# Normalising two groups one stage early, ahead of the experts and ahead of the second cross attention, and reordering the start of the perceiver

## The chip, the core and the metric

The kernel runs on one core of a Trainium2 chip. The metric is the time of one execution on the device in microseconds (us). TensorE (PE in the profile) does the matmuls and transposes, VectorE (DVE) and ScalarE (ACT) work on SBUF and PSUM, GpSimd (POOL) works on SBUF, and SyncE (SP) issues the DMAs. TensorE's clock is granted at one of two levels, 1.2 or 2.4 GHz; the profile gives it as a share of the higher one, so 0.50 is the lower level.

## What is computed

Eight layers act in turn on x, 32 sequences of 128 tokens with 128 features, each with a gate and a residual, and each on a freshly normalised x:

```python
x = x + jnp.tanh(g_xattn[0]) * _L0_xattn_ref(_layernorm(x, axis=-1), ctx_768, ...)   # cosine
x = x + jnp.tanh(g_ffn[0]) * _L0_ffn_ref(_layernorm(x, axis=-1), ...)                # soft MoE
x = x + jnp.tanh(g_xattn[1]) * _L1_xattn_ref(_layernorm(x, axis=-1), ctx_768, ...)   # attention
x = x + jnp.tanh(g_ffn[1]) * _L1_ffn_ref(_layernorm(x, axis=-1), ...)                # experts
x = x + jnp.tanh(g_xattn[2]) * _L2_xattn_ref(ctx_768, _layernorm(x, axis=-1), mask, ...)  # perceiver
x = x + jnp.tanh(g_ffn[2]) * _L2_ffn_ref(_layernorm(x, axis=-1), ...)                # top-2 experts
x = x + jnp.tanh(g_xattn[3]) * _L3_xattn_ref(_layernorm(x, axis=-1), ctx_768, ...)   # attention
x = x + jnp.tanh(g_ffn[3]) * _L3_ffn_ref(_layernorm(x, axis=-1), ...)                # selected gelu
```

`_layernorm` subtracts the mean over the 128 features and divides by sqrt(variance + 1e-5). The change concerns where in time this normalisation is done for the sixth and the seventh layer, and the beginning of the fifth.

## The kernel before

x stays in SBUF (`x_resident`, 128 tokens on the partitions, 32 sequences by 128 features each). A **group** is 4 sequences (512 tokens); there are 8 groups. Each layer is one stage, a block in which each of the five engines runs its own instruction list in order, and the lists meet through semaphores. `end_layer` ends a stage: it clears the stage's semaphores, and a barrier lets no engine go on until all have come. So at a stage's start nothing of it is in flight, unless it was loaded earlier (`hold`, `load_ahead`) or belongs to a `Norm` that was `begun_before` and is taken over (`take_over`), as the last stage does with `norm7`.

`Norm` normalises a group in five steps: `vector_stats` on VectorE (4 BN_STATS on L142, 4 BN_AGGR on L146), `gpsimd_rstd` on GpSimd (add eps on L152, power -0.5 on L155), `vector_normalise` on VectorE (4 TENSOR_SCALAR on L162, from SBUF to SBUF), `tensor_turn` on TensorE (4 transposes, L173) and a copy by ScalarE into `xT`.

**The perceiver** (`layer4_perceiver`) runs in slots t = -4 to 8. In slot t VectorE takes the statistics of group t+4 (latents, then the context that SyncE loaded on L1760), normalises group t+3, and handles scores of group t, outputs of group t-1. Four slots thus fill the pipeline. SyncE first issues six small loads (`vecs`: gains and shifts of the norms, L219), then one context load per group. GpSimd first clears the latent half of the mask (MEMSET of 128x4096, L1764), waits in `bias.gpsimd_start` until VectorE has gated the output bias (L193), and then goes through the slots: roots of the mean squares (L1770, L1774), rstd of the latents (L1779), rstd of the context (L152, L155), the bias added to x (L203). In slot -3 VectorE waits for the `vecs`, makes `q_gain` (L1863) and the gated bias (L193) and then normalises the first group (L162). At the stage's end, in slot 7, it does `mask_scores(7, 1)`, `normalise_outputs(6)` (L1845), `update(6)` (L1855), and in slot 8 `invert_sums(7)` (L1840), `normalise_outputs(7)`, `update(7)`. TensorE's `weigh(7, 0)` (L2024) waits for `update(6)`.

**The top-2 experts** (`layer5_experts`): SyncE loads the router `gw`, then `b1` and `w1` (512 KB), then `b2` and `w2`, then the next stage's weights. VectorE takes statistics and normalises all eight groups. TensorE does `tensor_turn(0)`, waits for the router and for `w1`, then for each g `tensor_turn(g)`, `route(g-1)` and three expert matmuls `expand` (L1407). After the top-2 choice a loop runs over 64 units m = 8g + e: TensorE's `mix(m)` (8 matmuls on L1441, into one of three banks), which waits until the adds of unit m-3 are done, and VectorE's four adds of unit m (L1396); at the first unit of a group VectorE also adds the bias (L1383). x of group g is final after unit 8g + 7.

**The second cross attention** (`layer6_attention`): VectorE normalises groups 0 and 1, TensorE turns group 0 and then projects q, k and v (24 tiles, L1005 and L1008), for which the first context load (L823) has to be there.

## Time and profile before

| | |
|---|---|
| time of three executions | 2225.99, 2230.44, 2232.36 us; median 2230.44 |
| the profiled execution | 2237.18 us, of it 2235.4 in the span of the trace |
| mean granted clock of TensorE | 0.931 |
| busy share | PE 89%, DVE 71%, ACT 56%, POOL 36% |
| stages touched, from the span's start | perceiver 1357.4 to 1546.7; top-2 experts 1547.6 to 1704.3; second cross attention 1705.2 to 2183 |

How to read the rows further down. A row of the timeline gives start, duration (both us from the span's start), engine, line, operation, out<-in, shapes, the count of merged instructions, and in square brackets how long the engine had been idle before it and what released it. A row of busy times by stretch gives from:to, its length, then the busy time and count of PE, PEld (weight loads), DVE, ACT and POOL, then the granted clock, the DMA share and GB/s. A row of DMA issues gives out<-in, the queue, the count, the size and the time from issue to landing. TensorE is the engine that is busy almost all the time, so a microsecond counts where TensorE stands idle: at the stages' starts and ends.

### The profile page before, as it was taken

To read this page: it belongs to the slowest core of one execution; us is meant where nothing else is said; L and a number is where in the kernel's file an instruction comes from. 1 tells how busy PE (TensorE), PEld (TensorE's weight loads), DVE (VectorE), ACT (ScalarE), POOL (GpSimd) and SP (SyncE) were. 2 spreads that over 40 slices of the span, in tenths; PEclk is the share of its full clock that TensorE was granted. 3 is DMA by queue.
4 is the path that set the end of the run, shared out by engine and by line. 5 is a ranking of instruction groups with operands and counts; after the bars stand their busy time and mean duration, and the time that the engine had idled before them with its cause. 6 is when DMAs were issued, how large, how long until landed. Compare 5 with 4: busy or idle time off the path is not lost. (4 is left out here: it accounts for less than half of the span.)

```text
span 2235.4 us, 49066 instructions
## 1 busy us (share of the span) xinstructions
PE 1997.5 (89%) x18071; PEld 1509.9 (68%) x18071; DVE 1576.7 (71%) x3176; ACT 1247.1 (56%) x2824; POOL 793.7 (36%) x692
## 2 busy tenths in 40 slices
PE   6668999999997799969999996897998799999986
PEld 3358989898987566646666664675585566666666
DVE  5689999999997888844444435765476666666666
ACT  3269888888882576742323323784522466656652
POOL 1034454444553233305444544432000233323333
PEclk7579999999999899989999998897999899999995
DMA  2100000000000200016345430001000000000001
GB/s 60 44 1 8 9 15 10 13 14 9 14 8 12 73 9 10 2 36 135 77 88 122 95 77 18 11 1 54 1 1 8 5 4 5 5 5 5 1 1 39
DMA packets 41417, 61.80 MB, mean 28 GB/s; under 512 B 9464, under 2 KB 18208, under 8 KB 40800
## 3 DMA queue, kind: packets, MB, share of 16 engines
q1 hardware_dynamic: 41184, 58.66, 10.8%
q8 instruction: 151, 2.47, 0.5%
q14 instruction: 82, 0.67, 0.1%
HBM read 56.02 MB, written 2.62 MB: 26 GB/s over the span
## 5 line engine op out<-in xcount | busy, mean ns | idle before, releaser
L842 POOL TENSOR_TENSOR a_probs<-a_probs,a_rsums 128x1024 f32<-128x1024 f32 x64 | 121.4, 1898 | 318.9 <-DVE a_rsums L892 318.9
L1545 POOL TENSOR_TENSOR f_h<-f_gated,f_w_spread 128x512 f32<-128x512 f32 x128 | 161.9, 1271 | 196.5 <-DVE f_gated L1599 93.4
L1599 DVE TENSOR_TENSOR f_gated<-f_silu,f_up 128x512 f32<-128x512 f32 x128 | 87.1, 685 | 184.5 <-PE f_up L1676 169.6
L1639 ACT ACTIVATE f_silu<-f_gate 128x512 f32<-128x512 f32 x128 | 76.2, 597 | 222.8 <-PE f_gate L1676 220.4
L2375 ACT ACTIVATE f_combine<-f_logits,f_neg_row_max 128x128 f32<-128x128 f32 x512 | 198.5, 396 | 0.5 <-DVE f_neg_row_max L2233 0.5
L2194 POOL TENSOR_TENSOR f_slot_sum<-f_slot_sum,f_logits 128x512 f32<-128x512 f32 x96 | 122.7, 1279 | 181.1 <-DVE f_slot_max L2312 98.7
L1691 PEld LDWEIGHTS f_acc<-f_down,f_h 128*128 128x128 f32 x1024 | 129.7, 193 | 42.3 <-issue 37.4
L2202 POOL TENSOR_TENSOR f_acc<-f_acc,f_row_factor 128x512 f32<-128x512 f32 x128 | 136.4, 1067 | 60.6 <-DVE f_slot_max L2312 38.5
L2436 PE MATMUL f_give_bank<-f_y,f_combineT 128*128 128x128 f32 x1024 | 140.2, 280 | 12.0 <-DVE f_y L2282 7.5
L880 DVE TENSOR_REDUCE a_negmax<-a_score_bank 128x8 f32<-128x1024 f32 x64 | 78.2, 1222 | 102.7 <-PE a_score_bank L1026 102.7
L2425 PE MATMUL f_slot_bank<-f_logits,f_xn 128*128 128x128 f32 x1024 | 136.5, 276 | 6.1 <-issue 5.1
L2463 PE MATMUL f_logit_bank<-f_phi,f_xT 128*128 (+1 forms) x1024 | 137.4, 280 | 3.8 <-ACT f_logits L2355 3.8
L2436 PEld LDWEIGHTS f_give_bank<-f_y,f_combineT 128*128 128x128 f32 x1024 | 125.2, 193 | 19.7 <-DVE f_y L2282 13.4
L1676 PE MATMUL f_gate<-f_xT,f_gate_up 128*128 128x512 f32 x256 | 134.5, 608 | 2.0 <-DVE f_gated L1599 1.9
L2298 DVE TENSOR_TENSOR f_logits<-f_logits,f_neg_slot_max 128x512 f32<-128x512 f32 x128 | 132.6, 1036 | 3.8 <-ACT f_combine L2375 3.4
L1691 PE MATMUL f_acc<-f_down,f_h 128*128 128x128 f32 x1024 | 132.6, 277 | 2.2 <-POOL f_h L1545 2.2
L1676 PE MATMUL f_up<-f_xT,f_gate_up 128*128 128x512 f32 x256 | 131.6, 596 | 0.0
L2463 PEld LDWEIGHTS f_logit_bank<-f_phi,f_xT 128*128 128x128 f32 x1024 | 127.4, 196 | 4.4 <-ACT f_logits L2355 4.3
L2425 PEld LDWEIGHTS f_slot_bank<-f_logits,f_xn 128*128 128x128 f32 x1024 | 124.5, 192 | 7.9 <-issue 6.4
L2413 PE MATMUL f_expert_bank<-f_w,f_slots 128*32 128x128 f32 x4096 | 128.0, 276 | 1.4 <-issue 1.4
L2413 PEld LDWEIGHTS f_expert_bank<-f_w,f_slots 128*32 128x32 f32 x4096 | 109.6, 111 | 10.2 <-issue 2.4
L953 ACT ACTIVATE a_probs<-a_probs 128x1024 f32<-128x1024 f32 x64 | 67.8, 1060 | 71.6 <-DVE a_probs L883 71.6
(331 smaller groups left out, 4985.4 us busy)
## 6 DMA issues: line engine op xcount, KB each, us to landing
f_w_spread<-f_routing_rows SPq DMA_DIRECT2D x64, 512.0 KB, 8.8
f_w<-in_f_w SPq DMA_DIRECT2D x16, 256.0 KB, 2.5
a_cT<-in_ctxT SPq DMA_DIRECT2D x16, 192.0 KB, 2.6
f_gate_up<-in_f_guT SPq DMA_DIRECT2D x1, 2048.0 KB, 8.1
out<-x_resident SPq DMA_DIRECT2D x8, 256.0 KB, 2.4
c_cT<-in_ctxT SPq DMA_DIRECT2D x8, 192.0 KB, 2.7
a_ctx<-in_ctx SPq DMA_DIRECT2D x8, 192.0 KB, 2.5
f_phi<-in_f_phi SPq DMA_DIRECT2D x1, 1024.0 KB, 5.2
```

What stands on the lines that cost most here:

```text
L842: nc.gpsimd.tensor_tensor(probs[:, u], probs[:, u], rsums[:, u, :].unsqueeze(2).to_broadcast([S, 8, S]), ALU.mult).then_inc(normalised, 1)
L1545: nc.gpsimd.tensor_tensor(h[:, u % KEPT, :], gated[:, u % 2, :], w_spread[:, u // PER, u % PER, :], ALU.mult).then_inc(weighted, 1)
L1676: nc.tensor.matmul(ps[step % 2][:, :], gu_w[:, step, k, :], norm.xT[:, s, :], start=True, stop=True).then_inc(done, 1)
L1691: last = nc.tensor.matmul(acc[s][:, j * D:(j + 1) * D], h[:, u % KEPT, j * S:(j + 1) * S], down_w[:, u, :], start=u == 0 and j == 0, stop= ...
L2194: nc.gpsimd.tensor_tensor(slot_sum[:, :, :], slot_sum[:, :, :] if g > 1 else raw[:, (m - 1) % RING], raw[:, m % RING], ALU.add).then_inc(p ...
L2202: nc.gpsimd.tensor_tensor(acc[:, group(g), :], acc[:, group(g), :], factor[:, m // GROUPS % 3, group(g)].unsqueeze(2).to_broadcast([S, G, D]),
L2298: nc.vector.tensor_tensor(e, e, wide(neg_slot[:, m // GROUPS % 3, :]), ALU.add).then_inc(shifts, 1)
L2375: last = nc.scalar.activation(back[:, m % BACKS, j, :], raw[:, m % RING, j, :], ACT.Exp, bias=neg_row[:, k, b:b + 1], accum_out=row_part[: ...
L2413: last = nc.tensor.matmul(expert_banks[m % 2][rows, j * D:(j + 1) * D], slots[:, m % KEPT, j, rows], w_s[:, k, e, :], start=True, stop=True)
L2425: last = nc.tensor.matmul(slot_bank[:, j * CH:(j + 1) * CH], xn[:, g * G + j, :], raw[:, m % RING, j, :], start=True, stop=True)
L2436: last = nc.tensor.matmul(give_banks[m % 2][:, j * D:(j + 1) * D], backT[:, m % TURNED, j, :], y[:, m % KEPT, j, :], start=True, stop=True)
L2463: last = nc.tensor.matmul(logit_banks[m % 2][:, j * CH:(j + 1) * CH], xT[:, g * G + j, :], phi_c[:, c, :], start=True, stop=True)
```

## The change

Four things change. The norms of the top-2 experts (`norm5`) and of the second cross attention (`norm6`) are made once, before the perceiver's weights, and are handed to two stages each. The perceiver takes the statistics of groups 0 and 1 in slot 7, ahead of `update(6)`, has GpSimd make their rstd, and normalises them at the start of slot 8; the experts begin with the statistics of group 2. The experts' loop takes the statistics of group 0 after unit 24 and of group 1 after unit 32, and normalises them after units 40 and 48; the attention begins without any of that work. In the perceiver, SyncE issues the first two context loads ahead of the six `vecs`, GpSimd's MEMSET comes after the first group's rstd (slot -3), and its wait for the gated bias only in slot 0.

```diff
             @block.sync
             def _(sp):
-                load(sp, weights, loads)
                 for j in range(GROUPS):
+                    if j == 2:
+                        load(sp, weights, loads)
                     if j >= 2:
                         sp.wait_ge(n_c.xn_done, j - 1)
                     sp.dma_start(c_nat[:, j % 2], nat_groups[:, j // 2, j % 2]).then_inc(ctx_landed[j % 2], 16)
...
-                nc.gpsimd.memset(neg[:, :, LAT, :], 0.0).then_inc(neg_done, 1)
-                bias.gpsimd_start(pool)
                 for t in SLOTS:
+                    if t == -3:
+                        nc.gpsimd.memset(neg[:, :, LAT, :], 0.0).then_inc(neg_done, 1)
+                    if t == 0:
+                        bias.gpsimd_start(pool)
...
+                    if t == GROUPS - 1:
+                        next_norm.gpsimd_rstd(pool, 0, 0, 0)
+                        next_norm.gpsimd_rstd(pool, 0, 1, 1)
...
+                    if t == GROUPS:
+                        next_norm.vector_normalise(dve, 0, 0, 0)
+                        next_norm.vector_normalise(dve, 0, 1, 1)
...
+                    if t == GROUPS - 1:
+                        dve.wait_ge(updated, 2)
+                        next_norm.vector_stats(dve, 0, 0, 0)
+                        next_norm.vector_stats(dve, 0, 1, 1)
                     if there(t - 1):
                         update(t - 1)
```

The experts and the attention:

```diff
             def _(pool):
-                for g in range(GROUPS):
+                for g in range(2, GROUPS):
                     norm.gpsimd_rstd(pool, *at(g))
+                for g in range(2):
+                    next_norm.gpsimd_rstd(pool, *at(g))
...
-                norm.vector_stats(dve, *at(0))
-                norm.vector_stats(dve, *at(1))
-                for g in range(GROUPS):
-                    if g >= 2:
-                        dve.wait_ge(norm.turned, g - 1)
+                norm.vector_stats(dve, *at(2))
+                norm.vector_stats(dve, *at(3))
+                for g in range(2, GROUPS):
+                    dve.wait_ge(norm.turned, g - 1)
                     norm.vector_normalise(dve, *at(g))
...
                     last.then_inc(added, 1)
+                    if m in (3 * E, 4 * E):
+                        next_norm.vector_stats(dve, *at(m // E - 3))
+                    if m in (5 * E, 6 * E):
+                        next_norm.vector_normalise(dve, *at(m // E - 5))
...
-                norm.vector(dve, *FIRST)
-                norm.vector(dve, *SECOND)
                 dve.wait_ge(held.landed, held.all)
                 bias.vector_start()
```

**GpSimd at the perceiver's start** (`a_neg` is the mask, `a2l` the norm of the latents, `a2c` that of the context). Before:

```order
L1764 MEMSET a_neg 128x32x128
L1779 TENSOR_TENSOR a2l_rstd<-a2l_var_eps,minus_half 128x4
L152 TENSOR_TENSOR a2c_var_eps<-a2c_mean_var,eps 128x4
L155 TENSOR_TENSOR a2c_rstd<-a2c_var_eps,minus_half 128x4
L1779 TENSOR_TENSOR a2l_rstd<-a2l_var_eps,minus_half 128x4
```

After:

```order
L1783 TENSOR_TENSOR a2l_rstd<-a2l_var_eps,minus_half 128x4
L152 TENSOR_TENSOR a2c_var_eps<-a2c_mean_var,eps 128x4
L155 TENSOR_TENSOR a2c_rstd<-a2c_var_eps,minus_half 128x4
L1768 MEMSET a_neg 128x32x128
L1783 TENSOR_TENSOR a2l_rstd<-a2l_var_eps,minus_half 128x4
```

The MEMSET has moved from ahead of the first group's rstd to behind it, ahead of the second group's.

**VectorE at the perceiver's end and the experts' start** (`a_o` are the outputs of the perceiver, `f_stats` to `f_xn` the norm of the experts; the two branches are the stage's boundary). Before:

```order
L1845 TENSOR_TENSOR a_o<-a_out_bank,a_rsum 128x512
L1855 SCALAR_TENSOR_TENSOR x_resident<-a_out_bank,gates,x_resident 128x512
L1840 RECIPROCAL a_rsum<-a_prob_sums 128x8
L1845 TENSOR_TENSOR a_o<-a_out_bank,a_rsum 128x512
L1855 SCALAR_TENSOR_TENSOR x_resident<-a_out_bank,gates,x_resident 128x512
L1753 UNCONDITIONAL_BRANCH
L1338 UNCONDITIONAL_BRANCH
L142 BN_STATS f_stats<-x_resident 128x6 x4
```

After:

```order
L1852 TENSOR_TENSOR a_o<-a_out_bank,a_rsum 128x512
L142 BN_STATS f_stats<-x_resident 128x6 x4
L146 BN_AGGR f_mean_var<-f_stats 128x2 x4
L142 BN_STATS f_stats<-x_resident 128x6 x4
L146 BN_AGGR f_mean_var<-f_stats 128x2 x4
L1862 SCALAR_TENSOR_TENSOR x_resident<-a_out_bank,gates,x_resident 128x512
L162 TENSOR_SCALAR f_xn<-x_resident,f_mean_var,f_rstd 128x128 x8
L1847 RECIPROCAL a_rsum<-a_prob_sums 128x8
L1852 TENSOR_TENSOR a_o<-a_out_bank,a_rsum 128x512
L1862 SCALAR_TENSOR_TENSOR x_resident<-a_out_bank,gates,x_resident 128x512
```

Two groups' statistics now stand ahead of `update(6)`, and their normalisation behind it.

**VectorE in the experts' loop** (`a_stats`, `a_xn`: the norm of the second cross attention), after, from the first unit of the fourth group on; before, the rows on L1396 and L1383 only alternate there:

```order
L1393 SCALAR_TENSOR_TENSOR x_resident<-f_mix_bank,f_w_gated,x_resident 128x128 x4
L142 BN_STATS a_stats<-x_resident 128x6 x4
L146 BN_AGGR a_mean_var<-a_stats 128x2 x4
L1393 SCALAR_TENSOR_TENSOR x_resident<-f_mix_bank,f_w_gated,x_resident 128x128 x28
L1380 TENSOR_TENSOR x_resident<-f_logit_bank,x_resident 128x512
```

Statistics stand between the adds of units 24 and 25. The attention's list on VectorE now begins with the gated bias (L193).

## Rows read from the trace of the kernel before

**Rows 1.** Page, busy time, share of the span and instructions of each engine.
```profile
PE 1997.5 (89%) x18071; PEld 1509.9 (68%) x18071; DVE 1576.7 (71%) x3176; ACT 1247.1 (56%) x2824; POOL 793.7 (36%) x692
```
**Rows 2.** Timeline of POOL at the perceiver's start.
```profile
1357.42 3.51 POOL L1764 MEMSET a_neg<- 128x4096 f32 x1 [3.02 <-POOLq L72]
1364.44 1.01 POOL L1779 TENSOR_TENSOR a2l_rstd<-a2l_var_eps,minus_half 128x4 f32<-128x4 f32 x1 [3.51 <-DVE a_gated_bias L193]
...
1365.70 1.01 POOL L155 TENSOR_TENSOR a2c_rstd<-a2c_var_eps,minus_half 128x4 f32<-128x4 f32 x1
```
**Rows 3.** Timeline of DVE in the same stretch.
```profile
1358.89 2.07 DVE L1793 TENSOR_SCALAR a2l_var_eps<-a2l_mean_var 128x4 f32<-128x4 f32 x1
1362.87 0.74 DVE L142 BATCH_NORM_STATS2 a2c_stats<-a_ctx 128x6 f32<-128x96 f32 x4 [1.91 <-DMA a_ctx<-in_ctx]
1363.75 0.38 DVE L146 BATCH_NORM_AGGREGATE a2c_mean_var<-a2c_stats 128x2 f32<-128x6 f32 x4
...
1366.74 1.05 DVE L162 TENSOR_SCALAR a2c_xn<-a_ctx,a2c_mean_var,a2c_rstd 128x96 f32<-128x96 f32 x4 [2.38 <-POOL a2c_rstd L155]
```
**Rows 4.** Timeline of SP there, and a DMA issue with its time to landing.
```profile
1357.41 0.32 SPq L219 DMA_DIRECT2D a_vecs<-in_a_lnx_g  x1
...
1360.13 0.98 SPq L1760 DMA_DIRECT2D a_ctx<-in_ctx  x2
...
a_vecs<-in_a_kn SPq DMA_DIRECT2D x1, 0.5 KB, 2.1
```
**Rows 5.** Timeline in the soft MoE: another memset, and VectorE's normalisation beside it.
```profile
122.34 3.51 POOL L2175 MEMSET f_acc<- 128x4096 f32 x1
...
122.43 3.57 DVE L2223 TENSOR_SCALAR f_xn<-x_resident,f_mean_var,f_rstd 128x128 f32<-128x128 f32 x1 [0.17 <-POOL f_rstd L2173]
```
**Rows 6.** Timeline of DVE and PE at the perceiver's end.
```profile
1527.31 0.69 DVE L1845 TENSOR_TENSOR a_o<-a_out_bank,a_rsum 128x512 f32<-128x512 f32 x1
1530.67 0.75 DVE L1855 SCALAR_TENSOR_TENSOR x_resident<-a_out_bank,gates,x_resident 128x512 f32<-128x512 f32 x1 [2.67 <-PE a_out_bank L2069]
...
1541.19 0.69 DVE L1845 TENSOR_TENSOR a_o<-a_out_bank,a_rsum 128x512 f32<-128x512 f32 x1 [9.28 <-PE a_out_bank L2024]
...
1531.56 3.53 PE L2024 MATMUL a_out_bank<-a_kv,a_probsT 128*128 128x64 f32 x16 [1.00 <-DVE x_resident L1855]
```
**Rows 7.** Timeline of DVE, PE, SP at the experts' start; w1's time to landing.
```profile
1547.71 0.87 DVE L142 BATCH_NORM_STATS2 f_stats<-x_resident 128x6 f32<-128x128 f32 x4 [1.03 <-PEq L72]
...
1550.01 0.38 DVE L146 BATCH_NORM_AGGREGATE f_mean_var<-f_stats 128x2 f32<-128x6 f32 x4
...
1554.09 1.09 PE L173 MATMUL f_turn_bank<-ident,f_xn 128*128 128x128 f32 x4 [1.28 <-DVE f_xn L162]
...
1548.52 0.42 SPq L219 DMA_DIRECT2D f_w<-in_f_w1T  x1
...
f_w<-in_f_w1T SPq DMA_DIRECT2D x1, 512.0 KB, 3.7
```
**Rows 8.** The experts' loop: busy times of a stretch, then DVE and PE timeline.
```profile
1620.00:1640.00 20.00, 20.00 (x137) 16.23 (x137) 15.64 (x54) 5.30 (x8) 0.00 (x0) 1.00 0.00 1
...
1622.97 2.29 DVE L1396 SCALAR_TENSOR_TENSOR x_resident<-f_mix_bank,f_w_gated,x_resident 128x128 f32<-128x128 f32 x8 [0.62 <-PE f_mix_bank L1441]
...
1625.78 1.06 PE L1441 MATMUL f_mix_bank<-f_w,f_h 128*128 128x128 f32 x8
```
**Rows 9.** Timeline of SP and PE at the attention's start; the context's time to landing.
```profile
1705.18 0.84 SPq L823 DMA_DIRECT2D a_cT<-in_ctxT  x2
...
1711.35 2.05 PE L1005 MATMUL a_project_bank<-a_xT,a_wq 128*128 128x512 f32 x2 [0.78 <-ACT a_xT L179]
...
a_cT<-in_ctxT SPq DMA_DIRECT2D x2, 192.0 KB, 2.8
```
**Rows 10.** Busy times, granted clock: two groups of the perceiver, root to root.
```profile
1418.45:1439.12 20.67, 19.50 (x125) 15.83 (x125) 13.96 (x38) 15.02 (x37) 8.91 (x7) 0.90 0.04 10
1439.12:1456.60 17.48, 16.52 (x114) 12.96 (x114) 13.98 (x38) 15.01 (x37) 8.92 (x6) 1.00 0.05 13
```

More of the change, by code:

```diff
@@ L767, in pair_at, with layer6_attention @@
     return (at, p) if p < PAIRED else (after, p - PAIRED) if after else None
-def layer6_attention(core, ctxT, held, next_norm):
+def layer6_attention(core, norm, ctxT, held, next_norm):
     nc, HEADS, DH = core.nc, 16, 64
@@ L786, in layer6_attention @@
         out_bank, mix_bank = core.psum(ctx, "a3_out_bank", [128, 512]), core.psum(ctx, "a3_mix_bank", [128, 512])
[L787 removed]
+        norm.take_over(mix_bank)
         start_banks = [project_banks[0][:, :], project_banks[1][:, :], turn_bank[:, 0:512], turn_bank[:, 512:1024]]
@@ L835, in _ @@
                 pool.sem_inc(normalised, 2)
-                for at in (FIRST, SECOND):
-                    norm.gpsimd_rstd(pool, *at)
                 def normalise(at, p):
@@ L1251, in _, with layer5_experts @@
                 nc.tensor.matmul(pick_bank[:, 0:B], mirror[:, :], mirrored[:, :], start=True, stop=True).then_inc(picked, 1)
-def layer5_experts(core, gate_wT, w1T, b1, w2T, b2, ahead):
+def layer5_experts(core, norm, gate_wT, w1T, b1, w2T, b2, ahead, next_norm):
     nc, E, TOP = core.nc, 8, 2
@@ L1270, in layer5_experts @@
         mix_banks = [core.psum(ctx, f"f2_mix_bank{k}", [128, 512]) for k in range(3)]
-        norm = Norm(core, ctx, "f2", turn_bank)
+        norm.take_over(turn_bank)
         gw, w1, b1_s, w2, b2_s = (sb("gw", [D, E]), sb("w1", [D, E, D]), sb("b1", [D, E]), sb("w2", [D, E, D]),
@@ L1694, in _, with layer4_perceiver @@
                 turns(pe, group)
-def layer4_perceiver(core, ctx_nat, lnx_g, lnx_b, lnl_g, lnl_b, q_gamma, k_gamma, held):
+def layer4_perceiver(core, ctx_nat, lnx_g, lnx_b, lnl_g, lnl_b, q_gamma, k_gamma, held, next_norm):
     nc, H, DH = core.nc, 2, 64
@@ L2521, in build @@
             core.end_layer()
+        norm5 = Norm(core, ctx, "f2", None, begun_before=True)
+        norm6 = Norm(core, ctx, "a3", None, begun_before=True)
         with ExitStack() as weights:
@@ L2536, in build @@
             layer4_perceiver(core, t["ctx"], t["a2_lnx_g"], t["a2_lnx_b"], t["a2_lnl_g"], t["a2_lnl_b"],
-                             t["a2_qn"], t["a2_kn"], held4)
+                             t["a2_qn"], t["a2_kn"], held4, norm5)
             core.end_layer()
@@ L2544, in build @@
                 ("wo", [128, 8, D], F32, t["a3_wo"]), ("bo", [S, D], F32, t["a3_bo"])])
-            layer5_experts(core, t["f2_gateT"], t["f2_w1T"], t["f2_b1"], t["f2_w2T"], t["f2_b2"], held6)
+            layer5_experts(core, norm5, t["f2_gateT"], t["f2_w1T"], t["f2_b1"], t["f2_w2T"], t["f2_b2"], held6, norm6)
             core.end_layer()
-            layer6_attention(core, t["ctxT"], held6, norm7)
+            layer6_attention(core, norm6, t["ctxT"], held6, norm7)
             core.end_layer()
```

1 line of the change is left out of this document (removed).

## The prediction
> **What bounds the kernel now.** I first read the page's busy shares [rows 1]: TensorE is busy 89% of the span, so what can be won lies where it stands idle, and the change touches three such places, each at the beginning of a stage. For these I read the timeline engine by engine, looking at which wait ends last. At the perceiver's start TensorE waits for VectorE's first normalised context group, which begins at 1366.74 [rows 3]; behind it stands GpSimd, which was idle 3.51 us until VectorE had made the gated bias and only then, from 1364.44, made both rstd [rows 2]. At the experts' start the second transposition begins at 1554.09, 1.28 us idle, released by VectorE's normalisation [rows 7]. At the attention's start the first projection begins at 1711.35, behind statistics, rstd, normalisation and turn [rows 9]. In the experts' loop TensorE is the bound: 20.00 of 20 us busy, VectorE 15.64 [rows 8]. Then I read the granted clock by stretch [rows 10], since the stages' starts fall into its lower level.
>
> **Perceiver, start.** Two edits aim at the chain to 1366.74. The context load is issued 2.72 us earlier (1357.41 instead of 1360.13, rows 4). VectorE started on the context 2.74 us after its issue (1362.87, rows 3), so now at about 1360.0. Statistics and aggregation end 1.26 us later (1363.75 + 0.38 against 1362.87): 1361.3. The small and the large op of GpSimd took 0.3 and 1.01 us (the latter is row L155), and the latents' rstd is out of the way by 1360.2: both rstd stand at 1362.6. The old path had them at 1365.70 + 1.01 = 1366.7. That would be 4.1 us. But VectorE's first normalisation stands behind a wait for the six small loads, now issued behind the two context loads. Six issues took 2.72 us, the two context issues 0.98 [rows 4]; the last small one is thus issued at 1357.41 + 0.98 + 5 x 0.45 = 1360.65 and lands 2.1 us later [rows 4], at 1362.8, or somewhat later behind 384 KB of context. With the two short TENSOR_SCALARs (q_gain, gated bias, 0.3 us together by the distance of such ops) normalisation could start at 1363.1 to 1363.4, a gain of some 3.4 us.
>
> It will not, I expect, because of what now runs beside it. The MEMSET, 3.51 us [rows 2], is the next instruction of GpSimd and starts at about 1362.6. Before, it ran from 1357.42 to 1360.93, and VectorE's TENSOR_SCALAR on L1793, of a few elements, lasted from 1358.89 to 1360.96, 2.07 us [rows 3]: it ended when the MEMSET did. The same is to be seen in the soft MoE: MEMSET 122.34 to 125.85, the TENSOR_SCALAR that began at 122.43 ended at 126.00 after 3.57 us [rows 5]. BN_STATS beside the first MEMSET was not held. So a TENSOR_SCALAR from SBUF to SBUF waits for the end of a MEMSET that has begun. q_gain and the gated bias are such ops. If the MEMSET begins at 1362.6 (range 1362.4 to 1362.9), q_gain ends at 1366.2; if q_gain gets in first by a moment, the MEMSET begins behind it and holds the gated bias. Either way normalisation starts at about 1366.4: **gain 0.35 us** instead of 3.4. Bounds: 0 (context lands 0.3 us later) and 3.4 (nothing is held). Before, the MEMSET was covered by the wait for the load; it now lies on the path.
>
> The Trainium skill, SBUF — State Buffer, section "Who interferes with whom", says that VectorE in a two-port mode and GpSimd exclude each other for the whole instruction, whoever issues first; by that rule the sum is the one below, and a page without it would make it 3 us larger. The rows agree for a MEMSET that had begun, and none shows the two arriving together.
>
> The wait for the gated bias, moved to slot 0, costs nothing: it is made in slot -3.
>
> **Perceiver, end.** Eight statistics and eight aggregations go ahead of `update(6)`. Two groups took from 1547.71 to 1550.39, 2.68 us [rows 7]. The hole is from 1528.00 to 1530.67, 2.67 us [rows 6], and the wait for `updated` adds perhaps 0.05. `update(6)` comes about 0.1 us late, and TensorE's L2024 waits for it [rows 6]: **loss 0.1 us**; bounds 0 and 0.3. The eight normalisations (about 2.2 us) stand behind `update(6)`, and VectorE has 9.28 us of idle time until 1541.19 [rows 6]; GpSimd's two rstd fall into a time when it has nothing else. Free; without that cover it would be 2.2 us.
>
> **Experts, start.** TensorE turns group 0 at once (1547.7) and ScalarE copies it by 1549.5. Then TensorE waits for w1: issued 1548.52, landed 3.7 us later, 1552.2 [rows 7]. The second turn begins there instead of at 1554.09: **gain 1.85 us**. That load is what is late next; the work of VectorE and GpSimd up to 1554.09 [rows 7] was partly hidden behind it. Group 2's statistics start at once and its normalisation by 1550.5, well before TensorE wants it. Bounds: 1.3 (w1 0.5 us later) and 2.2.
>
> **Experts, loop.** VectorE gets statistics of one group after units 24 and 32 (half of 2.68, 1.34 us each) and normalisations of some 1.1 us (the context's four took 1.05, rows 3) after units 40 and 48, 4.9 us together. It has 4.4 idle in 20 us [rows 8] and the insertions stand a whole group of units apart. The closest case: after a group's first unit VectorE idled 0.62 us until 1622.97 [rows 8]; with 1.34 inserted it is 0.7 late, its next unit is added at 1624.85 instead of 1624.1, and TensorE asks for that at 1625.78 [rows 8]. The three banks leave 0.9 us. So **no cost**; bounds 0 and 2.7 (if every insertion stopped TensorE for the part beyond its 0.62).
>
> **Attention, start.** Nothing of VectorE or GpSimd stands ahead any more. TensorE turns group 0 at 1705.3, ScalarE has it in SBUF by 1707; next late is the context load, issued 1705.18, landed 2.8 us later [rows 9], 1707.98. The first projection starts at 1708.0 instead of 1711.35: **gain 3.35 us**; bounds 2.9 and 3.7. The second group was turned only behind 24 projections and was no limit.
>
> **Sum.** 0.35 - 0.1 + 1.85 - 0 + 3.35 = 5.45 us. It is made in the profiled execution (2237.18 us, span 2235.4); the median of the runs is 6.7 us less, and start-up gaps are the same in each, so I take it off the median: 2230.44 - 5.4 = **2225.0 us**, 0.24% less. A measurement of this kernel can tell about 0.3%, 6.7 us, from no change.
>
> **The clock.** All starts run at the lower level. Two groups of the perceiver that differ in nothing else took 20.67 us at 0.90 and 17.48 us at 1.00 [rows 10]; a dip so costs 3.2 us. The change shifts work against such dips without making more; I put it at 0, with 3 us either way.
>
> **Rivals.**
> (A) As above, 2225.0; own range 2221.5 to 2229. 62%.
> (B) The MEMSET holds nothing, or only the q_gain, so that the perceiver starts 3.4 us earlier: 5.4 + 3.05 = 8.5 us, 2222.0. For it: no row shows the two arriving together. Against: rows 3 and 5. 11%.
> (C) The clock does better: at the attention's start TensorE's one gap becomes two shorter ones, and the perceiver's early dips may shrink. One dip less, 3.2 us [rows 10]: 8.6 us, 2221.8. 15%.
> (D) The early work is not as hidden as that, or the loads land later, so that the change does not do what it says: loop 2.7, perceiver's end 0.3 and loads 1.2 us worse: 5.4 - 4 = 1.4 us, 2229.0. For it: the statistics fill their hole to 0.01 us. 7%.
> (E) **Slower.** The change moves TensorE's first work in the perceiver, and the clock dips in each of the five groups that come after the first of rows 10, too. Price 3.2 us each [rows 10], 16 us in all: 2230.4 - 5.4 + 16 = 2241. It decides from the second such group on (6.4 against 5.4). Against: TensorE's gaps within these groups stay the same, 0.95 busy. 5%.
>
> **How the numbers follow.** Likeliest is A, 2225.0. The range takes in B, C and D with the clock's 3 us: 2219.0 to 2231.5, about 8 in 10. Faster by over 0.3%: most of B and C and a quarter of A, 0.39. Slower by over 0.3%: E, 0.05. Within: 0.56.
>
> **What would show it.** In the profile of the changed kernel: the MEMSET at about 1362.6 after the same start, with q_gain or the gated bias lasting over 3 us beside it, and the first context normalisation at 1366.4 (B: 1363.3); `update(6)` about 2.75 us behind `normalise_outputs(6)`, with the statistics filling that hole; the experts' second turn released by the load of w1, 4.5 us after the stage's start instead of 6.4; units 24 to 56 with no wait of L1441 for VectorE; the first projection 2.8 us after the attention's start instead of 6.2, released by the DMA. The prediction is wrong if the clock's dips change by more than one, or if a load that lands last now lands later than it did.

## The result, and the profile after

The changed kernel took 2224.09 us (median of 12 runs, 2220.59 to 2235.62) against 2229.91 us (median of 12, 2225.99 to 2235.18): **ratio 0.9971, 95% interval [0.9959, 0.9983]**. On another chip it was 0.9964 [0.9949, 0.998]. That is 0.29% faster, at the edge of what was called measurable, and real: neither interval holds 1. In microseconds the interval is 3.8 to 9.1, so the times by themselves don't tell the forecast of 5.4 us from the rivals with 8.5. The trace does. The profiled execution took 2224.08 us, of it 2222.1 in the span.

Busy time of each engine from the page of the changed kernel, answering [rows 1]:

```profile
PE 1991.1 (90%) x18071; PEld 1504.8 (68%) x18071; DVE 1576.5 (71%) x3176; ACT 1247.4 (56%) x2824; POOL 793.6 (36%) x692
```

The counts are the same on every engine: work was moved, none was removed. TensorE's 6.4 us less are a matter of its clock, as the last rows of this section show.

**The perceiver's start.** The timeline of POOL in the changed kernel, answering [rows 2]; the first number of a row is its start, the second its duration:

```profile
1362.10 0.20 POOL L152 TENSOR_TENSOR a2c_var_eps<-a2c_mean_var,eps 128x4 f32<-128x4 f32 x1 [1.32 <-DVE a2c_mean_var L146]
1362.38 1.01 POOL L155 TENSOR_TENSOR a2c_rstd<-a2c_var_eps,minus_half 128x4 f32<-128x4 f32 x1
1363.33 3.51 POOL L1768 MEMSET a_neg<- 128x4096 f32 x1
```

The timeline of DVE there, answering [rows 3]:

```profile
1359.52 0.17 DVE L1800 TENSOR_SCALAR a2l_var_eps<-a2l_mean_var 128x4 f32<-128x4 f32 x1
1360.76 0.74 DVE L142 BATCH_NORM_STATS2 a2c_stats<-a_ctx 128x6 f32<-128x96 f32 x4 [1.06 <-DMA a_ctx<-in_ctx]
1363.62 0.15 DVE L1870 TENSOR_SCALAR a_q_gain<-a_vecs 128x1 f32<-128x1 f32 x1 [1.60 <-DMA a_vecs<-in_a_kn]
1363.69 3.23 DVE L193 TENSOR_SCALAR a_gated_bias<-a_bo,gates 128x128 f32<-128x128 f32 x1
1363.89 3.79 DVE L162 TENSOR_SCALAR a2c_xn<-a_ctx,a2c_mean_var,a2c_rstd 128x96 f32<-128x96 f32 x4
1367.61 1.10 DVE L162 TENSOR_SCALAR a2l_xn<-x_resident,a2l_mean_var,a2l_rstd 128x128 f32<-128x128 f32 x4
```

The timeline of SP, answering [rows 4]:

```profile
1358.04 0.96 SPq L1762 DMA_DIRECT2D a_ctx<-in_ctx  x2
```

This stage began 0.63 us later than in the profile of before (1358.04 against 1357.41 for SyncE's first issue), for reasons that lie ahead of the change, so times are taken from there. The MEMSET began at 5.29 us and ended at 1366.84. The gated bias began in it, lasted 3.23 us and ended at 1366.92. VectorE's instructions behind it may be shown as begun earlier, but all of them end behind that. The context was normalised at 9.64 us (1363.89 + 3.79), before at 10.38 (1366.74 + 1.05, rows 3): a gain of 0.74 us. The variance's TENSOR_SCALAR, 2.07 us long in [rows 3] beside the MEMSET, is 0.17 us long now that no MEMSET runs beside it.

**The perceiver's end and the experts' start.** The timeline of DVE around `update(6)`, answering [rows 6]:

```profile
1525.15 0.69 DVE L1852 TENSOR_TENSOR a_o<-a_out_bank,a_rsum 128x512 f32<-128x512 f32 x1
...
1528.04 0.38 DVE L146 BATCH_NORM_AGGREGATE f_mean_var<-f_stats 128x2 f32<-128x6 f32 x4
1528.51 0.75 DVE L1862 SCALAR_TENSOR_TENSOR x_resident<-a_out_bank,gates,x_resident 128x512 f32<-128x512 f32 x1
1529.18 2.13 DVE L162 TENSOR_SCALAR f_xn<-x_resident,f_mean_var,f_rstd 128x128 f32<-128x128 f32 x8
1535.04 0.69 DVE L1852 TENSOR_TENSOR a_o<-a_out_bank,a_rsum 128x512 f32<-128x512 f32 x1 [3.61 <-PE a_out_bank L2038]
```

The timeline of PE at the experts' start, answering [rows 7]:

```profile
1541.31 1.09 PE L173 MATMUL f_turn_bank<-ident,f_xn 128*128 128x128 f32 x4 [1.89 <-PEq L72]
1545.62 1.09 PE L173 MATMUL f_turn_bank<-ident,f_xn 128*128 128x128 f32 x4 [3.22 <-DMA f_w<-in_f_w1T]
```

From the outputs of group 6 to `update(6)` it is 3.36 us (1528.51 - 1525.15), as before (1530.67 - 1527.31, rows 6). The statistics fit their hole. The normalisations stand in a hole that was 9.28 us wide and still leaves 3.61. (The width itself depends on the clock: in a second profile of the kernel before, below, the hole was 5.28 us.) The second turn now waits for w1 and begins 4.36 us after the stage's start at 1541.26; before, it was 6.44.

**The experts' loop.** The timeline of DVE around the first insertion:

```profile
1635.15 0.86 DVE L142 BATCH_NORM_STATS2 a_stats<-x_resident 128x6 f32<-128x128 f32 x4
1636.16 0.38 DVE L146 BATCH_NORM_AGGREGATE a_mean_var<-a_stats 128x2 f32<-128x6 f32 x4
1636.46 4.58 DVE L1393 SCALAR_TENSOR_TENSOR x_resident<-f_mix_bank,f_w_gated,x_resident 128x128 f32<-128x128 f32 x16
```

The busy times of two stretches of 20 us (from:to, length, PE, PEld, DVE, ACT, POOL, clock, DMA share, GB/s), answering [rows 8]:

```profile
1620.00:1640.00 20.00, 20.00 (x140) 16.36 (x138) 16.61 (x62) 5.30 (x8) 1.21 (x2) 1.00 0.00 1
1640.00:1660.00 20.00, 20.00 (x137) 16.32 (x136) 16.95 (x64) 5.16 (x8) 1.21 (x2) 1.00 0.00 1
```

After the 1.3 us of statistics VectorE does 16 adds without a pause, until it has caught up. TensorE is busy for all of the 20 us in both stretches. The lengths of the loop, in the table below, say the same: with these insertions it took 95.3 to 97.0 us, without them 95.3 to 97.0.

**The attention's start.** The timeline of PE, answering [rows 9]:

```profile
1694.21 1.09 PE L173 MATMUL a_mix_bank<-ident,a_xn 128*128 128x128 f32 x4 [3.87 <-PEq L72]
1696.25 2.07 PE L1001 MATMUL a_project_bank<-a_xT,a_wq 128*128 128x512 f32 x2 [0.95 <-DMA a_cT<-in_ctxT]
```

And that of SP:

```profile
1693.55 0.80 SPq L823 DMA_DIRECT2D a_cT<-in_ctxT  x2
```

The first projection begins 2.70 us after the load's issue; before, it was 6.17 (1711.35 - 1705.18). ScalarE's copy of the turned group was ready only 0.3 us before the load (1695.33 + 0.60 = 1695.93), so the two waits end almost together.

By stage the four gains are 0.74 + 0.0 + 2.08 + 3.47 = **6.3 us**. The two profiled spans differ by 13.3 us (2235.4 - 2222.1). Of the other 7.0 us most turns up as soon as the same kernel is profiled twice. These are the busy times from the first normalised latents to the start of the experts, first of the kernel before:

```profile
1367.71:1547.65 179.94, 151.44 (x896) 115.82 (x896) 111.36 (x277) 122.06 (x289) 68.27 (x45) 0.88 0.03 8
```

Of the same kernel in a second profile:

```profile
1368.35:1542.06 173.71, 145.38 (x896) 110.67 (x896) 111.29 (x277) 122.11 (x289) 68.22 (x45) 0.92 0.03 8
```

And of the changed kernel:

```profile
1367.61:1541.26 173.65, 144.74 (x896) 110.26 (x896) 115.59 (x301) 121.95 (x289) 70.64 (x49) 0.92 0.03 8
```

VectorE, ScalarE and GpSimd are busy for the same time to 0.1 us in the first two. TensorE with the same 896 matmuls is 6.06 us shorter at a clock of 0.92 instead of 0.88, and the stretch is 6.23 us shorter. The profile of before with which the prediction was made had caught a poor draw of the clock.

### The profile page after: what moved, and what is told of

Its sections match the earlier page's. It is cut to its first block and busy times, and to the rows that moved or that the text cites. A ratio compares the mean times of both kernels' runs of the same rounds, so it can differ in the third digit from the quotient of the medians.

```text
span 2222.1 us, 49070 instructions
## 1 busy us (share of the span) xinstructions
PE 1991.1 (90%) x18071; PEld 1504.8 (68%) x18071; DVE 1576.5 (71%) x3176; ACT 1247.4 (56%) x2824; POOL 793.6 (36%) x692
```

## The experiments

Every kernel was profiled. All but `memset_half`, `q_gain_four` and `before_again`, which ran once each for their traces, were timed in turn with the kernel before on the same chip. The ratio is that to the kernel before, with its 95% interval; the table's other columns are read from the timelines. "Start" is the time from SyncE's first issue of the perceiver to the beginning of the first group's latent normalisation (L162), which comes when the context's four are all but done, "2nd turn" that from the experts' start to the second transposition, "projection" that from the last add of the experts' loop to the first projection. The last four columns are lengths of stretches that the clock makes longer or shorter: the last root of the perceiver to the experts' start, the experts' third turn to the first add of the loop, the loop, and the first projection of the attention to the last stage.

| kernel | ratio | span | start | 2nd turn | projection | last group | to loop | loop | attention |
|---|---|---|---|---|---|---|---|---|---|
| before | 1 | 2235.4 | 10.30 | 6.44 | 7.11 | 38.97 | 45.67 | 96.77 | 472.60 |
| before_again | one run | 2229.8 | 10.23 | 6.43 | 7.10 | 33.86 | 45.66 | 96.68 | 472.52 |
| after | 0.9971 [0.9959, 0.9983] | 2222.1 | 9.57 | 4.36 | 3.70 | 34.75 | 43.99 | 95.32 | 473.75 |
| after_again | 0.9964 [0.9949, 0.998] | 2222.7 | 9.68 | 4.49 | 3.77 | 34.73 | 43.98 | 95.32 | 475.02 |
| memset_first | 0.9958 [0.9941, 0.9975] | 2224.9 | 6.88 | 4.57 | 4.20 | 38.91 | 43.99 | 96.97 | 470.90 |
| memset_half | one run | 2225.0 | 7.87 | 4.49 | 3.84 | 34.58 | 44.01 | 95.31 | 475.34 |
| q_gain_four | one run | 2218.1 | 9.57 | 4.59 | 3.66 | 34.12 | 44.19 | 96.78 | 472.76 |
| no_reorder | 0.9979 [0.9965, 0.9993] | 2217.9 | 10.34 | 4.35 | 3.76 | 34.88 | 43.97 | 96.98 | 471.02 |
| reorder_only | 0.9998 [0.9982, 1.0014] | 2227.8 | 9.57 | 6.43 | 7.10 | 34.02 | 44.02 | 95.32 | 475.22 |
| experts_only | 1.0007 [0.9993, 1.0021] | 2229.5 | 10.29 | 4.59 | 7.17 | 34.79 | 43.98 | 96.97 | 471.13 |
| attention_only | 1.0008 [0.9995, 1.0021] | 2230.4 | 10.37 | 6.43 | 3.86 | 39.05 | 45.68 | 96.69 | 470.72 |
| attention_again | 0.9985 [0.997, 0.9999] | 2226.0 | 10.46 | 6.43 | 3.89 | 34.70 | 44.41 | 96.56 | 470.88 |
| w1_early | 0.9956 [0.9942, 0.9971] | 2223.8 | 6.96 | 1.88 | 3.56 | 38.59 | 43.97 | 96.98 | 470.86 |
| all_early | 0.9957 [0.9941, 0.9973] | 2221.7 | 6.98 | 1.88 | 3.51 | 33.90 | 44.31 | 96.66 | 471.17 |

The three columns of waits repeat to about 0.25 us from kernel to kernel wherever the same code stands there (once, the projection of `memset_first`, to 0.5). The four columns of the clock take one of a few values. Whether the code has a part in which value is drawn is taken up at the end of the next section.

### Theory and rivals

The theory is the prediction's: the MEMSET that has begun holds VectorE's TENSOR_SCALARs and eats most of what the reordering wins at the perceiver's start, and the two early norms bring what the load that is late next leaves. The rivals: something else ends last at the perceiver's start; and the gain of the times is the clock's, not that of the waits.

### The changed kernel again

No edit. 

> The changed kernel itself, for a second profile and as a mate on the same chip. My theory (loads and the MEMSET end last at the three starts): 5.4 us less than before, ratio 0.9976; in the profile the same distances as in the first one to within 0.1 us (first latent normalisation 9.5 us after the perceiver's start, second turn of the experts 4.4, first projection of the attention 2.7), while the stretches between them differ by up to 5 us with the dips of the granted clock. The rival, that the extra time won in the first profile (13 us of span against 5.8 us of medians) belongs to the change: the span is again some 13 us under that of before.

It took 2224.65 us (median of 7) against 2232.49 (median of 21). The waits stand where they stood (9.68, 4.49, 3.77). The result is repeatable.

### The MEMSET back at the head of GpSimd's list

```diff
+                nc.gpsimd.memset(neg[:, :, LAT, :], 0.0).then_inc(neg_done, 1)
                 for t in SLOTS:
-                    if t == -3:
-                        nc.gpsimd.memset(neg[:, :, LAT, :], 0.0).then_inc(neg_done, 1)
```

> The changed kernel with the MEMSET back at the head of GpSimd's list; loads and the wait for the gated bias stay moved. If the MEMSET, once begun, holds VectorE's TENSOR_SCALARs, it now runs beside the wait for the context load, the gated bias lasts 0.28 instead of 3.2 us, and the first context normalisation starts about 3.0 us earlier relative to the perceiver's start; time 3 us under the changed kernel, 8.4 us under before, ratio 0.996. If the MEMSET holds nothing (rival): no difference from the changed kernel.

The timeline of POOL in this kernel:

```profile
1358.09 3.51 POOL L1766 MEMSET a_neg<- 128x4096 f32 x1 [3.02 <-POOLq L72]
...
1362.96 1.01 POOL L155 TENSOR_TENSOR a2c_rstd<-a2c_var_eps,minus_half 128x4 f32<-128x4 f32 x1
```

The timeline of DVE:

```profile
1359.56 2.06 DVE L1799 TENSOR_SCALAR a2l_var_eps<-a2l_mean_var 128x4 f32<-128x4 f32 x1
1363.71 0.15 DVE L1869 TENSOR_SCALAR a_q_gain<-a_vecs 128x1 f32<-128x1 f32 x1 [1.52 <-DMA a_vecs<-in_a_kn]
1363.78 0.28 DVE L193 TENSOR_SCALAR a_gated_bias<-a_bo,gates 128x128 f32<-128x128 f32 x1
1364.00 1.05 DVE L162 TENSOR_SCALAR a2c_xn<-a_ctx,a2c_mean_var,a2c_rstd 128x96 f32<-128x96 f32 x4
```

The gated bias takes 0.28 us instead of 3.23, and the latents' normalisation begins 6.88 us after the stage's start: 2.7 us earlier than with the MEMSET in slot -3 (expected were 3.0). The MEMSET still holds an instruction, the variance's TENSOR_SCALAR (2.06 us), but that is done long before VectorE has the small loads. They end last now (q_gain, released by them, begins at 1363.71), together with GpSimd's rstd, done at 1363.97. So at this place the late MEMSET costs 2.7 us. In the time it is 0.9958 against 0.9964 for the changed kernel on the same chip, by medians 4.3 us and by means (2223.1 against 2224.3) 1.2 us less: of the right sign, but the means are not told apart, and the time by itself doesn't show the 2.7 us.

### Half of the MEMSET

```diff
                     if t == -3:
-                        nc.gpsimd.memset(neg[:, :, LAT, :], 0.0).then_inc(neg_done, 1)
+                        nc.gpsimd.memset(neg[:, 0:B // 2, LAT, :], 0.0)
+                    if t == -1:
+                        nc.gpsimd.memset(neg[:, B // 2:, LAT, :], 0.0).then_inc(neg_done, 1)
```

> The changed kernel with the MEMSET in two halves of 1.76 us, one in slot -3 and one in slot -1. My theory: the gated bias is held until the end of the first half, so it lasts about 1.5 instead of 3.2 us and the first context normalisation starts 1.75 us earlier relative to the stage's start. Rival (something else ends at that moment, a load): it lasts as long as before.

The timeline of POOL:

```profile
1365.12 1.80 POOL L1768 MEMSET a_neg<- 128x2048 f32 x1
```

The timeline of DVE:

```profile
1365.48 1.52 DVE L193 TENSOR_SCALAR a_gated_bias<-a_bo,gates 128x128 f32<-128x128 f32 x1
```

A MEMSET of half the size takes 1.80 us, and the gated bias is held for 1.52 us, again until its end (1366.92 and 1367.00). The latents' normalisation begins at 7.87 us, 1.7 us earlier than with the whole one. The hold goes by the length of the MEMSET: this is the mechanism, and no load or root that would stand in the same place whatever the MEMSET's size.

### A q_gain of four elements

In the changed kernel the gated bias was held and q_gain, which stood ahead of it and began 0.29 us into the MEMSET, was not. The two differ in size: one element on each partition against 128. Here q_gain computes four columns, of which the third is used:

```diff
-        q_gain = sb("q_gain", [128, 1])
+        q_gains = sb("q_gain", [128, 4])
+        q_gain = q_gains[:, 2:3]
...
-                        nc.vector.tensor_scalar(q_gain[:, :], vecs[:, 4:5], DH ** -0.5, None, ALU.mult).then_inc(gain_done, 1)
+                        nc.vector.tensor_scalar(q_gains[:, :], vecs[:, 2:6], DH ** -0.5, None, ALU.mult).then_inc(gain_done, 1)
```

> The changed kernel with q_gain made for four columns of the small loads instead of one (the same value is used). In the profile of the changed kernel the one-element TENSOR_SCALAR took 0.15 us beside the running MEMSET, and the 128-element one behind it 3.2. If the one-element form is free of the MEMSET because of its size, the four-element form is held like L1793 in the kernel before (2.07 us), and lasts some 3.2 us until the MEMSET's end; the gated bias is then short. If q_gain merely got in by arrival, this one is short again.

The timeline of POOL:

```profile
1358.86 3.51 POOL L1769 MEMSET a_neg<- 128x4096 f32 x1
```

The timeline of DVE:

```profile
1359.16 3.23 DVE L1871 TENSOR_SCALAR a_q_gain<-a_vecs 128x4 f32<-128x4 f32 x1 [1.61 <-DMA a_vecs<-in_a_kn]
1359.24 3.22 DVE L193 TENSOR_SCALAR a_gated_bias<-a_bo,gates 128x128 f32<-128x128 f32 x1
```

Of four elements it is held for 3.23 us, of one it isn't (0.15, and 0.15 again in `after_again`, `reorder_only` and `memset_half`). The expectation had the gated bias short behind it, and that missed: it is shown as begun 0.08 us behind q_gain, still within the hold, lasts 3.22 us and ends 0.07 us behind q_gain's end. The start is at 9.57 us as in the changed kernel. So which of the two is held makes no difference to the time.

The Trainium skill, VectorE: DVE Perf Modes, section "What auto-detection actually checks", ties the two-port mode to a single source and a destination in SBUF whose outermost dimensions other than one are both even or equal. An operand of one element has no such dimension, and that section doesn't say what then holds; the pair of rows (0.15 us for one element, 3.23 for four) shows that it isn't held.

### The perceiver's start as before, the norms early

Against the changed kernel:

```diff
             def _(sp):
+                load(sp, weights, loads)
                 for j in range(GROUPS):
-                    if j == 2:
-                        load(sp, weights, loads)
```

and GpSimd's MEMSET and its wait for the gated bias at the head of its list again.

> The changed kernel with the perceiver's start as before (six small loads first, MEMSET and the wait for the gated bias first); the early normalisations stay. My theory: the reorder brings 0.35 to 0.7 us, so this is within 0.7 us of the changed kernel, 5 us under before. Rival (the reorder brings what it looks like on paper, 3.4 us): 2 us under before, 3.4 over the changed kernel.

The start is at 10.34 us again, the rest as in the changed kernel. By the traces most of the gain is thus the norms', 5.5 of 6.3 us, as forecast (5.1 of 5.45). The time is 0.9979 against 0.9964 for the changed kernel on the same chip; the intervals overlap, but the difference, 3.3 us, lies closer to the rival's 3.4 than to the 0.7 expected. It is the trace, with the start 0.7 us later and not 3.4, that speaks against the rival; the time doesn't settle it. Its profiled span is the shortest of all, 2217.9 us, and its other executions went up to 2232.69 us: one execution of a kernel says nothing here on its own.

### The reordering alone

The change's edits in the perceiver's start on the kernel before, nothing else.

> The kernel before with the perceiver's reorder alone. My theory: 0.3 to 0.7 us under before, no measurable difference. Rival: 3.4 us under before, ratio 0.9985.

The start is at 9.57 us, 0.7 us earlier, and the ratio 0.9998 [0.9982, 1.0014]: as the small gain would have it, and not told from none.

### The experts' norm early alone

Of its edits, against the kernel before:

```diff
+                    if t == GROUPS - 1:
+                        dve.wait_ge(updated, 2)
+                        next_norm.vector_stats(dve, 0, 0, 0)
+                        next_norm.vector_stats(dve, 0, 1, 1)
...
-                norm.vector_stats(dve, *at(0))
-                norm.vector_stats(dve, *at(1))
+                norm.vector_stats(dve, *at(2))
+                norm.vector_stats(dve, *at(3))
```

> The kernel before with the early normalisation for the experts alone. My theory: the second turn starts with the landing of w1, 4.4 us after the stage's start instead of 6.4, and the statistics at the perceiver's end cost nothing measurable: 1.8 to 2.1 us under before, ratio 0.9991. Rival (the clock wins or loses more by the shift): 3 us off that, either way.

The trace does what was expected: the second turn stands at 4.59 us instead of 6.43. The time doesn't show it: 1.0007 [0.9993, 1.0021]. A gain of 2 us would be 0.9991, just outside of the interval. This expectation missed.

### The attention's norm early alone, twice

Of its edits, against the kernel before:

```diff
+                    if m in (3 * E, 4 * E):
+                        next_norm.vector_stats(dve, *at(m // E - 3))
+                    if m in (5 * E, 6 * E):
+                        next_norm.vector_normalise(dve, *at(m // E - 5))
...
-                norm.vector(dve, *FIRST)
-                norm.vector(dve, *SECOND)
```

> The kernel before with the early normalisation for the second cross attention alone. My theory: the first projection starts 2.7 us after the stage's start instead of 6.2, released by the context's load, and the four insertions into the experts' loop cost nothing: 3.4 us under before, ratio 0.9985. Rival (the insertions stop TensorE): the loop is 1 to 3 us longer and the gain 0.5 to 2.5.

The first projection stands 3.86 us after the loop's end instead of 7.11. The time: 1.0008 [0.9995, 1.0021], which misses the 3.3 us (0.9985) clearly. Hence the same kernel was run again, on another chip:

> attention_only once more, for more executions and a second profile, since its first comparison gave 1.0008 where 0.9985 was expected, with the first projection 3.2 us earlier as it should be. If the missing gain was chance in the dips of the granted clock, this one gives about 0.9985, and the two together 0.999 to 0.9995. If the shift itself moves the later work into more dips, it gives 1.000 to 1.001 again, with the start 3.2 us earlier in the profile too, and stretches at the lower level that are longer elsewhere.

Now it is 0.9985 [0.997, 0.9999], what the trace says. The two ratios of one kernel lie 0.0023, 5 us, apart, where half an interval is 0.0013 and 0.0015. Between the two profiled executions a difference is to be seen in the stretch of the perceiver, which lies ahead of this edit; first of `attention_only`:

```profile
1367.63:1547.07 179.44, 149.59 (x896) 114.65 (x896) 111.25 (x277) 122.07 (x289) 68.27 (x45) 0.89 0.03 8
```

The same stretch of `attention_again`:

```profile
1369.35:1545.05 175.70, 146.93 (x896) 111.56 (x896) 111.34 (x277) 121.91 (x289) 68.24 (x45) 0.91 0.03 8
```

3.74 us in one stretch of two executions of one kernel, with the other engines' work the same to 0.2 us, is as much as the edit brings. These are single executions: they show how large such a difference can be, and not that it made the ratios differ.

### The kernel before, profiled again

No edit. 

> The kernel before, for a second profile. Theory: the distances at the three starts are as in the first profile to 0.1 us (10.3, 6.4 and 6.2 us), while the dips of the granted clock in the perceiver, the experts and the attention lie elsewhere and the span differs by several us. Rival (dips are fixed to the program): the same dips at the same places, span within 1 us of 2235.4.

2231.6 us, span 2229.8, 5.6 us less than in the first profile; the rows are shown with the result. Nearly all of it lies behind the perceiver's last root: 33.86 us instead of 38.97 up to the experts' start. This is the busy row of that stretch in the first profile:

```profile
1508.68:1547.65 38.97, 29.33 (x189) 25.34 (x187) 16.22 (x22) 18.62 (x50) 6.99 (x4) 0.80 0.00 1
```

And in the second:

```profile
1508.20:1542.06 33.86, 24.17 (x189) 20.57 (x187) 16.22 (x22) 18.50 (x50) 6.98 (x4) 0.96 0.01 1
```

In the first the clock fell to the lower level early in that stretch. The two rows of 4 us on either side of the fall, same columns:

```profile
1528.00:1532.00 4.00, 2.25 (x15) 1.86 (x15) 0.95 (x3) 3.10 (x10) 0.00 (x0) 0.96 0.00 0
1532.00:1536.00 4.00, 4.00 (x21) 4.00 (x21) 0.00 (x0) 0.02 (x1) 0.00 (x0) 0.50 0.02 4
```

TensorE had been busy for 2.25 of the 4 us before, and then 21 matmuls filled 4 us at 0.50. In the changed kernel it was busy for as much at that place, and the clock stayed up:

```profile
1526.00:1530.00 4.00, 2.30 (x18) 1.91 (x18) 3.62 (x21) 2.94 (x10) 2.43 (x4) 1.00 0.00 0
1530.00:1534.00 4.00, 3.26 (x30) 3.03 (x30) 1.42 (x7) 1.09 (x2) 0.00 (x0) 1.00 0.02 4
```

The early fall costs 5.1 us (38.97 - 33.86). The table shows it in four of fourteen profiles (`before`, `memset_first`, `attention_only`, `w1_early`, 38.6 to 39.05 us), with either form of the perceiver's end.

### w1 loaded a stage early, and then the context too

If the loads are late next, taking them away should bring more. `w1_early` is `memset_first` with gw, b1 and w1 loaded by SyncE behind the perceiver's context loads; `all_early` also loads the first two context groups of the attention during the experts. Part of the edit of `w1_early`:

```diff
                     sp.dma_start(c_nat[:, j % 2], nat_groups[:, j // 2, j % 2]).then_inc(ctx_landed[j % 2], 16)
+                load_ahead(sp, ahead)
...
-                load(sp, router_landed, [(gw[:, :], gate_wT)])
-                load(sp, first_landed, [(b1_s[:, :], b1), (w1[:, :, :], w1T)])
```

> memset_first, and in addition the experts' router, b1 and w1 are loaded during the perceiver (behind its context loads). If the load of w1 is what is late at the experts' start, the second turn now waits only for the first one and ScalarE's copy: it starts about 1.9 us after the stage's start instead of 4.4. 2.5 us under memset_first, ratio to before 0.995. Rival (something else stands right behind the load, such as group 2's rstd or the clock): under 1 us.

> w1_early, and in addition the attention's first two context loads are issued with its weights, in the experts' stage. The first projection then waits for turn and copy alone: 1.8 us after the stage's start instead of 2.7, so 0.9 us under w1_early; ratio to before 0.9945. Rival: none of it shows, as the clock at that start is at its lower level anyway and rises later.

The timeline of PE at the experts' start in `w1_early`:

```profile
1547.15 1.08 PE L173 MATMUL f_turn_bank<-ident,f_xn 128*128 128x128 f32 x4 [1.89 <-PEq L72]
1548.97 1.09 PE L173 MATMUL f_turn_bank<-ident,f_xn 128*128 128x128 f32 x4 [0.73 <-issue]
```

The timeline of PE at the attention's start in `all_early`:

```profile
1696.35 1.09 PE L173 MATMUL a_mix_bank<-ident,a_xn 128*128 128x128 f32 x4 [3.86 <-PEq L72]
1698.21 2.05 PE L1001 MATMUL a_project_bank<-a_xT,a_wq 128*128 128x512 f32 x2 [0.78 <-ACT a_xT L179]
```

In both the second turn stands at 1.88 us: 2.5 us more are taken out of the experts' start, which shows that w1 was what the changed kernel waits for there. For the attention the early load brings next to nothing (3.51 against 3.56 us): the projection no longer waits for the DMA but for ScalarE's copy of the turned group, and that ends where the load had ended. The wait has changed its name and kept its length. The 0.9 us expected of `all_early` missed.

The ratios are 0.9956 and 0.9957 (of 2231 us, 9.8 and 9.6 us less), against 0.9958 (9.4 us) for `memset_first` on its own. The 2.5 us are in the trace and not in these figures. `memset_first` and both of these have the lowest means of all that were timed (2223.1, 2222.4 and 2221.6 against 2224.3 and 2225.3 for the changed kernel, on several chips), and are not told from each other.

## Why the prediction was right

The time forecast was 2225.0 us, a gain of 5.4, of case A; measured are 2224.09, 5.8 less than before. Point by point:

- **Perceiver, start: mechanism right, size 0.35 forecast, 0.74 measured.** The MEMSET began at 5.29 us (forecast 5.2) and held the gated bias to its end; `memset_first` prices that at 2.7 us and `memset_half` shows that it goes by the MEMSET's length. The prediction counted q_gain among the held instructions; it began behind the MEMSET and wasn't held, which doesn't matter for the time. Mis-sized was the time behind the hold. The prediction added 0.3 us for the short ops and a whole normalisation of 1.05; in the trace the first normalisation is shown as begun at 1363.89, within the hold, and the context's four are done 0.84 us after the MEMSET's end (1367.68 - 1366.84). Rival B is excluded by the end of these rows. Their beginning would have misled: the sign of B was a normalisation begun at 1363.3, and less the 0.63 us by which the stage is later it is shown as begun at 1363.26.
- **Perceiver, end: loss 0.1 forecast, 0.0 measured** (3.36 us in both).
- **Experts, start: 1.85 forecast, 2.08 and 1.95 measured.** The second turn is released by w1, as forecast, 4.36 and 4.49 us after the stage's start (forecast 4.5). `w1_early` confirms the load as the next limit.
- **Loop: 0 forecast.** TensorE stays at 20.00 of 20 us with the insertions in it. VectorE is behind for 16 adds (four units) after the first insertion, and the three banks cover it. Rival D is excluded: neither the loop nor the perceiver's end nor a load came out worse.
- **Attention, start: 3.35 forecast, 3.47 measured,** released by the context load, 2.70 us after its issue (forecast 2.8). The forecast saw ScalarE's copy ready 1.0 us before the load; it was 0.3, so little was left for `all_early` to win.
- **The clock: put at 0, with 3 us either way.** Here the prediction was lucky rather than right. The prediction counted on dips of 3.2 us. Single differences run from 1.2 to 5.1 us (5.1 us in the last group of the perceiver, 1.7 us ahead of the loop, 1.2 to 1.7 in it, up to 4.6 in the attention), but there are several and they differ between executions of the same code; executions of the kernel before lie between 2222.19 and 2243.49 us. In a median over a dozen this goes down to one or two. The prediction named as a sign of being wrong that the dips change by more than one, and they did: against both profiles of before, the falls ahead of the loop and in it are gone from both profiles of the changed kernel, and the attention is 1.2 to 2.5 us longer. That the time came out is because these cancel. Against `before_again` the four columns of the clock add up to -0.9 us for `after` and +0.3 for `after_again`, which also leaves nothing of rival C's 3.2. The price itself was misread: the two groups of rows 10 don't "differ in nothing else", since TensorE did 125 matmuls in one and 114 in the other; 20.67 us at a mean of 0.90 are, as an estimate, 18.6 at 1.00, so that the clock's part of the 3.2 us is about 2. Rival E, falls in five more groups, did not come.

The sum of the stages is 6.3 us where 5.45 were forecast, and the medians say 5.8 and 7.8. It was right to take the sum off the median of the runs and not off the profiled execution: that had drawn a fall worth 5.1 us, and 2237.18 - 5.4 would have been 7.7 us off.

**What stays open.** The parts timed alone don't add up to the whole: by means, each against before on its own chip, the experts' norm alone gives 0.8 us more, the attention's alone 1.4 more and 3.6 less, the reordering alone 0.4 less, but both norms together 5.0 less and all of it 7.6 and 4.7 less. By the traces it should have been 2, 3.3, 0.7, 5.5 and 6.3 less than before. It may be chance: executions of one kernel scatter with a standard deviation of up to 4 us, a mean of 12 is good to 1.2 us, and `attention_only` missed once and hit once. It may also be that a shift of a stage's start makes some falls rarer or more frequent. One sign of that is the stretch ahead of the loop: 45.67 us in three of the five profiles without the early experts' norm, and in none of the nine with it (43.97 to 44.19). Three in five against none in nine would come by chance once in 36 times (the three all among those five of fourteen: 10 of 364 ways), and it was picked out of four stretches after the fact. The other sign is stronger. A loop of 95.3 us with an attention of 473.7 us or more stands in four profiles (`after`, `after_again`, `memset_half`, `reorder_only`), all among the five with the late MEMSET and none among the other nine; four of four would fall on those five by chance once in 200 times (5 of 1001 ways). Loop and attention together take 569.1 to 570.7 us in those five profiles and 567.4 to 569.4 in the rest, so if this is no chance, the late MEMSET costs up to 2 us more, far behind the place where it stands. It too was seen after the fact, no run was made to test it, and it is not shown. Also open is what happens when a TENSOR_SCALAR has begun first and a MEMSET comes to it: no run was made for that order, nor for another instruction of GpSimd in the MEMSET's place.

## What to carry to other kernels

Work taken out of the head of a stage is worth the distance to what is late next, and that is to be read off before anything is moved: here two loads, 2 us and 3.4 us away. A long MEMSET on GpSimd belongs where VectorE has no SBUF-to-SBUF TENSOR_SCALAR on the path; moving it out of the way of GpSimd's own roots put it in the way of VectorE, and 2.7 us of 3.4 were lost at that place. Where executions of one kernel scatter by more than the edit is worth, compare the same wait in several profiles, measured from its stage's start, and take the span of a single profile for nothing.

## What the runs showed of the hardware

- **A one-element TENSOR_SCALAR passes a MEMSET.** Beside a MEMSET on GpSimd that had begun 0.3 us before, a TENSOR_SCALAR from SBUF to SBUF of 128x1 took 0.15 us, of 128x4 3.23 us, of 128x128 3.23 us; with half the MEMSET (1.80 us) the last was held for 1.52. Without a MEMSET beside it, 128x4 took 0.17 and 128x128 0.28.
- **What stands behind the held instruction is begun within the hold.** Behind the gated bias, held from 1363.69, the first of the context's normalisations is shown as begun at 1363.89, and all four are done 0.84 us after the MEMSET's end, where the four by themselves took 1.05 us before. So less time passed behind the hold than their usual length.
- **The clock falls differently in executions of the same program.** The same 896 matmuls of the perceiver took 151.44 us at a mean clock of 0.88 and 145.38 at 0.92, with the other three engines' busy times the same to 0.1 us. The lengths of the affected stretches take few values (the perceiver's last group 33.9 to 34.9 or 38.6 to 39.1 us, ahead of the loop 44.0 to 44.4 or 45.7, the loop 95.3 or 96.6 to 97.0), and the slower executions are those with the lower mean clock: of 21 executions of the kernel before on one chip the fastest, 2224.35 us, has 0.938 and the slowest, 2239.83 us, 0.930.
